# ScalarE's order at the end of a step: the copy of the queries, the second copy of values and the passes over x1

## What was changed

On ScalarE, in slot 7, the bias of the queries and the copy of the queries move ahead of the second copy of values (before, they stood behind the sum over `x1`). And the last pass of the first normalisation for the next tile, `normalise_a`, moves ahead of the squares over `x1`. No instruction is added or taken away.

```diff
+                        if DD and s == 7:
+                            act.wait_ge(S["q_done"], d + 1)
+                            if positive(d):
+                                act.wait_ge(S["q_copied"], d)
+                            act.activation(qbias, sbank[:, 0, QC:QC + 1], ACT.Identity, bias=bqc[:],
+                                           scale=-HD ** -0.5).then_inc(S["qbias_ready"], 1)
+                            act.wait_ge(S["qbias_ready"], d + 1)
+                            if C:
+                                act.wait_ge(S["s_done"], (c + 1) * NB)
+                            act.activation(qsb[:], big1[:], ACT.Identity, bias=qbias, scale=HD ** -0.5) \
+                                .then_inc(S["q_copied"], 1)
                         if DD and s in (6, 7):
                             n = s - 6
                             act.wait_ge(S["v_done"], 3 * d + n + 1)
...
                             act.activation(sig[:], gact[:], ACT.Tanh, scale=0.5).then_inc(S["tanh_done"], 1)
                         if A and s == 7:
                             sum_b(a, p)
-                        if DD and s == 7:
-                            act.wait_ge(S["q_done"], d + 1)
-                            if positive(d):
-                                act.wait_ge(S["q_copied"], d)
-                            act.activation(qbias, sbank[:, 0, QC:QC + 1], ACT.Identity, bias=bqc[:],
-                                           scale=-HD ** -0.5).then_inc(S["qbias_ready"], 1)
-                            act.wait_ge(S["qbias_ready"], d + 1)
-                            if C:
-                                act.wait_ge(S["s_done"], (c + 1) * NB)
-                            act.activation(qsb[:], big1[:], ACT.Identity, bias=qbias, scale=HD ** -0.5) \
-                                .then_inc(S["q_copied"], 1)
+                        if s == 7 and live(a + 1, T):
+                            normalise_a(a + 1, 1 - p)
                         if A and s == 7:
                             square_b(a, p)
-                        if s == 7 and live(a + 1, T):
-                            normalise_a(a + 1, 1 - p)
```

## The computation

```python
x = x + jnp.tanh(g_xattn[0]) * _L0_xattn_ref(ctx, ctx, _layernorm(x))      # softmax(ctx x^T) ctx, 16 tiles of 128x1024
x = x + jnp.tanh(g_ffn[0]) * _L0_ffn_ref(_layernorm(x), ...)               # int8-like quantised gate/up/down, silu
x = x + jnp.tanh(g_xattn[1]) * _L1_xattn_ref(_layernorm(x), ctx, ...)      # q, k, v projections, 8 heads, windows of 16
x = x + jnp.tanh(g_ffn[1]) * _L1_ffn_ref(_layernorm(x), ...)               # router, relu^2 MLP, latent expert, layernorm
```

## The kernel as it stood

| what | value |
|---|---|
| median of 3 runs | 1636.63 us (1635.73 to 1642.53) |
| the profiled execution | 1640.27 us, span 1638.2 us |
| TensorE busy over the span | 1472.4 us, 90% |
| VectorE busy | 726.6 us, 44% |
| ScalarE busy | 584.9 us, 36% |
| GpSimd busy | 471.7 us, 29% |

### One profiled run, no edit

One profiled execution on the slowest core, in us unless ns is written; L12 is line 12 of the kernel. 1 busy time (PEld: TensorE's weight loads), 2 busy tenths in 40 slices (PEclk: granted clock), 3 DMA queues, 4 the chain that ended last, 5 costly groups with the idle time before them and its releaser, 6 DMA issues.

```text
span 1638.2 us, 33086 instructions
## 1 busy us (share of the span) xinstructions
PE 1472.4 (90%) x13380; PEld 923.2 (56%) x13490; DVE 726.6 (44%) x1590; ACT 584.9 (36%) x863; POOL 471.7 (29%) x619
## 2 busy tenths in 40 slices
PE   6578998999999897837999999999999999999995
PEld 3344455445555443315667676666676666666762
DVE  1236777777777776555443131131231311312202
ACT  1466666666666664222541211212112121021110
POOL 1157665556667664301210000000000000000100
PEclk9679999999999999867999999999999999999997
DMA  9323333333333222144641002011010020110101
GB/s 356 116 77 93 93 96 97 97 106 100 108 100 120 81 57 59 48 144 143 205 155 53 27 0 77 0 38 38 0 64 13 6 71 0 38 38 0 52 1 39
DMA packets 94845, 123.11 MB, mean 75 GB/s; under 512 B 13328, under 2 KB 71696, under 8 KB 94736
## 3 DMA queue, kind: packets, MB, share of 16 engines
q1 hardware_dynamic: 86672, 99.76, 19.5%
q10 hardware_dynamic: 8064, 21.85, 3.5%
HBM read 84.86 MB, written 18.87 MB: 63 GB/s over the span
## 4 chain that ended last, share of the span: by engine, by line
PE 46%; DMA 3%; DVE 3%; ACT 2%; issue 1%; POOL 0%; POOLq 0%; DVEq 0%; SPq 0%; ACTq 0%
PE ub L1389 23%; PE yb L1406 21%; PE xbank L1349 1%; DMA x_tiles<-in_up_w 1%; DMA inv_up_or_beta<-in_up_w 1%; PE lb L1369 1%; DVE down_lo L1232 1%; DMA inv_gate_or_gamma<-in_up_w 1%; DVE xT L1225 0%; ACT hT L1168 0%; DVE st L1193 0%; DVE hT L1265 0%; ACT hf L1164 0%; ACT rl L1160 0%; DMA inv_up_or_beta<-in_ln_beta 0%
## 5 line engine op out<-in xcount | busy, mean ns | idle before, releaser
L1265 DVE TENSOR_TENSOR hT<-hf,hT 128x512 bf16<-128x512 f32 x80 | 59.7, 747 | 538.7 <-ACT hT L1168 538.7
L1389 PE MATMUL ub<-xT,up_hi 128*128 128x256 bf16 x2048 | 254.9, 273 | 0.0
L1406 PE MATMUL yb<-down_hi,hT 128*128 128x512 bf16 x961 | 242.0, 379 | 3.3
L1389 PEld LDWEIGHTS ub<-xT,up_hi 128*128 128x128 bf16 x2048 | 200.4, 98 | 36.8
L1160 ACT ACTIVATE rl<-ub 128x512 f32<-128x512 f32 x64 | 38.1, 595 | 450.3 <-PE ub L1389 450.3
L414 POOL TENSOR_SCALAR kz<-kp,headmask 128x528 f32<-128x528 f32 (+1 forms) x256 | 180.9, 725 | 0.2 <-POOL kz L414 0.2
L1406 PEld LDWEIGHTS yb<-down_hi,hT 128*128 128x128 bf16 x1024 | 99.0, 98 | 103.7
L1389 PE MATMUL ub<-xT,up_lo 128*128 128x256 bf16 x1024 | 132.7, 273 | 0.0
L1406 PE MATMUL yb<-down_lo,hT 128*128 128x512 bf16 x512 | 131.4, 379 | 0.0
L945 PE MATMUL pvbank<-vbd,probsT 128*32 128x68 f32 x4096 | 98.5, 236 | 31.3 <-DMA vbd<-vt 15.7
L801 PE MATMUL sbank<-kz,qsb 128*32 128x376 f32 x1024 | 119.9, 543 | 0.0
(11 more groups left out here) (209 smaller groups left out, 2318.5 us busy)
## 6 DMA issues: line engine op xcount, KB each, us to landing
vbd<-vt SPq DMA_DIRECT2D x512, 34.0 KB, 1.9
x_tiles<-x_scratch SPq DMA_DIRECT2D x32, 512.0 KB, 3.4
x_tiles<-in_x SPq DMA_DIRECT2D x16, 512.0 KB, 3.9
ctxa<-in_ctx SPq DMA_DIRECT2D x16, 512.0 KB, 5.1
ctxT<-in_ctxT SPq DMA_DIRECT2D x16, 512.0 KB, 4.3
ctxc<-in_ctx SPq DMA_DIRECT2D x16, 512.0 KB, 3.5
x_scratch<-x3o ACTq DMA_DIRECT2D x16, 512.0 KB, 3.0
out<-x_tiles ACTq DMA_DIRECT2D x16, 512.0 KB, 2.7
```

The source lines that it names most:

```text
L1265: dve.tensor_tensor(hT[s][:, 1, :], hf[:], hT[s][:, 0, :], ALU.subtract).then_inc(S["hid_lo"], 1)
L1389: ins = pe.matmul(ub[:, c % 2, W2 * b:W2 * b + W2], w[wa][:, k, c0 + P * b:c0 + P * b + P], xT[xa][:, k, :], start=(q == 0 and k == 0), st ...
L1406: ins = pe.matmul(yb[:, j, HALF * h:HALF * h + HALF], hT[c % 2][:, xa, W2 * b + P * j:W2 * b + P * j + P], w[wa][:, k0 + b, HALF * h:HALF ...
```

## Timing with the edit

The kernel now needs 1.5% less time.

The changed kernel takes 1614.3 us, median of 4 runs (1611.94 to 1615.84), against 1637.5 us (1635.73 to 1642.53) of the kernel before in the same runs: ratio 0.9852, 95% interval 0.9826 to 0.9878, that is 23.2 us less. The profiled execution took 1615.84 us.

A forecast was written before the change was run, and what follows sets the result against it. The prediction took TensorE as the bound at the step boundary: scores 1.35 us earlier, less a later normalise_b and copy of xnT, leave about 0.9 us a step; 14 x 0.9 is 12.6 us, giving 1624 us, within 1611 to 1638.

The forecast's parts named there:

- The earlier scores: At the step boundary on TensorE: the next step's scores would start near 386.15 instead of 387.50, 1.35 us earlier.
- The clock: On TensorE just behind the gap ahead of the scores: granted clock 0.53, a possible second gain, given no size.
- The loss at the similarity: ScalarE would reach the copy of xnT, needed by TensorE's similarity, at about 392.9 instead of 393.74; about 0.9 us a step remains.
- 12 such steps, not 14: Over the whole kernel: some 14 steps would each gain 0.9 us, 12.6 us in all.
- The reason given for the later `normalise_b`: On ScalarE: squares over x1 come behind a next-tile pass of some 1.2 us, so normalise_b starts some 0.4 us later.
- The rival of the forecast: Low clock in the similarity; later normalise_b delays quantisation 0.4 us in 14 steps, 5.6 us: 1642. Slower by over 0.5%: 0.07.

## Review

### Why the prediction was right in kind and too small in size

**The main cause.** The gain, 23.2 us of 1637.5, is the move of the query copy ahead of the second copy of values. With that move alone the kernel took 1612.97 us; with the swap of the two passes alone it took 1641.0, no different from before (1639.22). The scores start 1.36 us earlier in each steady step, but the step is not shorter by that time as such. The move pays in two ways. Without the gap of 1.71 us ahead of the scores the clock stays at its full level behind them: with that gap merely filled, and the scores no earlier, the kernel took 1626.99 us and the steady step 36.57 us instead of 37.16. And the loads that a tile's first product of probabilities and values waits for are released earlier: with those loads alone released earlier the kernel took 1610.72 us, and its five steps at full clock 35.44 us with the gap still there, as against 35.42 in the changed kernel. Of the 1.74 us that a steady step gains, the clock is 0.59 by the first of these, and 1.15 is left for the loads. With the early loads in both kernels the query move is worth 7.1 us (1610.72 to 1603.63), about what the low clock costs in 7 of 12 steps there: 7 x (36.56 - 35.44) = 7.8 us.

**The earlier scores: right.** The forecast was a start 1.35 us earlier, from the projection's end at 383.6, a copy from there to 385.0, and the value copy behind it. Measured, from the matmul of the queries' bias to the scores it takes 4.76 us instead of 6.12, 1.36 less, and the scores now wait 0.44 us for the value copy, not for the queries.

**The clock: seen, but given no term in the sum.** Behind the gap of 1.71 us the granted clock was 0.53, which is its lower level of 1.2 GHz (1.00 is 2.4 GHz), and the forecast named a gain from that as possible. It was real. In 9 of 12 steady steps of the kernel before, scores to similarity took 7.8 us, in the other three 6.69. With the gap merely filled, by doing two small matmuls three times and with the scores no earlier, the clock stayed at 1.00, that stretch took 6.70 us, and the kernel took 1626.99 us instead of 1639.22. The Trainium skill (TensorE: Matmul & The Clock Gate, "What's actually happening") says that the throttled state is the default and that activity releases it. The trace agrees: the same matmuls at the same place ran at half clock (0.53) behind the idle stretch and at full clock (1.00) behind the filled one.

**The loss at the similarity: the step that failed.** The forecast took 0.45 us off each step, as the squares over `x1` come behind another pass, `normalise_b` comes later, and with it the copy of xnT for which the similarity waits. So 0.9 us a step was left, as if the similarity set the step. In the kernel before it did not: the similarity had no wait there, and the wait behind it, ahead of a tile's first product of probabilities and values, ended last: 6.9 us in 11 steps under no releaser's name and 2.5 us under that of the transposed probabilities. That wait is for the loads of value windows (`vbd`), which are released by the product of the previous tile's block 6, which follows the first scores. With those loads merely released earlier, in the kernel before, both waits were gone, similarity to the transposes of `qg` (a piece of the step that holds the first product) took 11.03 us in each step instead of 11.9 on average, and the kernel took 1610.72 us. In the changed kernel block 6 comes earlier, by 1.36 us through the scores and by 0.53 through the clock, and its loads with it, and the time that the similarity lost came out of this wait. So a step gains 1.36 + 0.53 - 0.14 = 1.75 us up to the first product (35.42 instead of 37.16 for the whole step) and not 0.9; from the first product on, a step takes the same 20.4 us in every kernel. There are 12 such steps, not 14: 20.9 us, and the rest of the 24 us comes while the pipeline fills and drains.

That the similarity came 0.93 us a step earlier, as forecast, is luck. From the matmul of the queries' bias to the similarity it took 12.81 us in the three full-clock steps of the kernel before, 13.96 in the nine others, and 12.74 in the changed kernel. At full clock the loss ate nearly all of the 1.36 us, not 0.45; what the average gained there is what the clock gave back.

**The reason given for the later `normalise_b`: not what binds in the changed kernel.** It comes 0.64 us later behind the projection of the queries (9.06 instead of 8.42), but not because of the swap. The squares wait for the mean from GpSimd, and that comes at 377.17, at the end of its own work; `normalise_a` only fills ScalarE's wait. (In the kernel before, where ScalarE does not wait for the mean, the swap alone did put `normalise_b` 1.1 us later, not 0.4, without a longer step.) With the order of the passes put back, and the loads early so that they hide nothing, the time was the same: 1602.39 us against 1603.63. The changed kernel's timeline shows GpSimd at work without a pause for 16.5 us, from a small product that ScalarE's sum for the next tile (line 487) releases, over the masks, to the mean:

```profile
396.07 0.19 POOL L400 TENSOR_TENSOR stats_a<-stats_a,neg_inv 128x1 f32<-128x1 f32 x1 [10.37 <-ACT xn L487]
...
398.54 2.08 POOL L414 TENSOR_SCALAR kz<-kp,headmask 128x528 f32<-128x528 f32 x3
...
412.59 0.19 POOL L385 TENSOR_TENSOR stats_b<-stats_b,neg_inv 128x1 f32<-128x1 f32 x1
```

That sum stands on ScalarE behind the quantisation, which needs `normalise_b` of the same step, and `normalise_b` needs the mean of the step before. By the timelines this is a ring outside TensorE, which comes round once in a step of 35.4 us. That it is what binds now is read, not tested: no run shortened GpSimd's work.

**The rival of the forecast: did not come.** It feared the low clock in the similarity behind the new gap of 1.31 us. From 383.6 to 386.0 us, where the similarity runs, the granted clock is 1.00, and over the steady steps (155 to 570 us) it is 1.00 as against 0.97 before. Nor did the later `normalise_b` make the step longer.

**What stays open.** Why the low clock comes in 9 of 12 steps behind the same gap of 1.7 us, and not in all, was not tried. That the clock and the loads make up the whole gain is read from those full-clock steps; the kernel before with the gap filled and the loads early at once was not run.

### What to carry to other kernels

A copy on which the next step's first matmuls wait goes ahead of those with a later reader. Before a loss further on is taken off such a gain, look at the next wait behind it: if that ends by something which the gain itself brings forward (here loads released by a product), the loss is paid out of it. When two bounds end within some tenths of a microsecond of each other, taking one away gives little: the early loads were worth 28.5 us before the change and 10.7 us behind it, most of that in the drain, and the query move 23.2 us alone and 7.1 us with the early loads.

### What the runs showed of the hardware

A gap of 1.71 us on TensorE, once in a step of some 37 us, was followed by half clock in 9 of 12 steady steps of the kernel before (in 7 of 12 with the passes swapped, and in 7 of 12 with the loads early); a gap of 0.84 us at the same place, or one of 1.31 us ahead of the similarity, in none of 12. In the kernel before the low clock began 0.3 to 1.7 us behind the end of the gap, not in it. An unnamed wait ("issue") ahead of a matmul was one for a DMA in this kernel: in the step shown the last load landed 0.09 us ahead of the matmul, and the wait went when the loads came earlier.
